# Typed pass of a graph network: 16 of 52 edge columns per chunk fetched by one-hot products on TensorE

**Profiler page.** How to read it: one execution, slowest core, us unless ns; L and a number is a source line. 1 busy time by engine, 2 the same in 40 slices (tenths; PEclk the granted TensorE clock), 3 DMA queues, 4 the chain that set the end, 5 groups by cost and what they waited for, 6 DMA issues and landing times. The chain is left out here.

```text
span 26718.7 us, 418371 instructions
## 1 busy us (share of the span) xinstructions
PE 18136.9 (68%) x155012; PEld 14838.1 (56%) x155012; DVE 15651.6 (59%) x40197; ACT 1451.1 (5%) x3069; POOL 19126.0 (72%) x17828
## 2 busy tenths in 40 slices
PE   0788959999679996999939898898898922000000
PEld 0677734444368885877728888888888820000000
DVE  3688866666658885777736666766667624111111
ACT  0000000000000000000001111111111100000000
POOL 1777757777657775777746888888888863777776
PEclk9999969999879997999969999999999955555555
DMA  4222212222211111111112323223232234111111
GB/s 79 66 72 72 71 41 43 46 48 46 41 32 37 37 38 32 31 32 32 32 19 34 40 36 40 35 36 40 36 39 37 36 20 127 21 21 22 22 21 17
DMA packets 1707131, 1084.72 MB, mean 41 GB/s; under 512 B 1291532, under 2 KB 1565932, under 8 KB 1672140
## 3 DMA queue, kind: packets, MB, share of 16 engines
q0 software_dynamic: 934304, 199.11, 13.0%
q1 hardware_dynamic: 661867, 435.33, 6.8%
q10 hardware_dynamic: 110016, 437.07, 4.2%
HBM read 607.13 MB, written 462.62 MB: 40 GB/s over the span
## 5 line engine op out<-in xcount | busy, mean ns | idle before, releaser
L2018 POOL DMA_INDIRECT bysrc<-sheaf_e_toadd,sheaf_e_torow x3224 | 5170.6, 1604 | 1319.9 <-issue 769.4
L2257 PE MATMUL sheaf_e_found<-sheaf_e_parts,sheaf_e_lowhot 128*128 128x238 bf16 x46872 | 5278.2, 273 | 972.0 <-DVE sheaf_e_lowhot L2069 500.9
L867 PE MATMUL gat_e_found<-gat_e_parts,gat_e_lowhot 128*128 128x266 bf16 (+1 forms) x36456 | 5581.8, 315 | 412.2 <-DVE gat_e_rows L836 257.8
L940 POOL DMA_INDIRECT gat_e_rows<-att_t,gat_e_index x4712 | 4476.8, 950 | 1461.7 <-issue 1433.3
L2257 PEld LDWEIGHTS sheaf_e_found<-sheaf_e_parts,sheaf_e_lowhot 128*128 128x128 bf16 x46872 | 4690.4, 102 | 1405.5 <-issue 587.6
L690 POOL DMA_INDIRECT rgcn_e_rows<-rel_t,rgcn_e_index x4464 | 4220.2, 945 | 1490.7 <-issue 1356.3
L867 PEld LDWEIGHTS gat_e_found<-gat_e_parts,gat_e_lowhot 128*128 128x128 bf16 x36456 | 3591.3, 99 | 2402.3 <-DVE gat_e_rows L836 282.1
L1748 PEld LDWEIGHTS rgcn_e_found<-rgcn_e_parts,rgcn_e_lowhot 128*128 128x128 bf16 x41664 | 4071.6, 100 | 409.9 <-issue 326.4
L1748 PE MATMUL rgcn_e_found<-rgcn_e_parts,rgcn_e_lowhot 128*128 128x224 bf16 x41664 | 4267.4, 266 | 6.5 <-DVE rgcn_e_lowhot L1601 6.4
L690 POOL DMA_INDIRECT typed_e_rows<-typed_t,typed_e_index x3224 | 3043.4, 944 | 995.9 <-issue 982.3
L2609 DVE TENSOR_TENSOR typed_e_weightp<-typed_e_weight,typed_e_rows 128x52 f32<-128x52 f32 x62 | 17.1, 276 | 3533.7 <-DMA typed_e_rows<-typed_t,typed_e_index 3533.7
(11 more groups left out here) (457 smaller groups left out, 16764.2 us busy)
## 6 DMA issues: line engine op xcount, KB each, us to landing
sheaf_e_allsrc<-src_d ACTq DMA_DIRECT2D x62, 1664.0 KB
sumsatt<-gat_e_sums ACTq DMA_DIRECT2D x62, 1404.0 KB
gat_e_rows<-att_t,gat_e_index POOLq DMA_INDIRECT x4712
typed_t<-typed_p_y SPq DMA_DIRECT2D x98, 765.0 KB
rgcn_e_rows<-rel_t,rgcn_e_index POOLq DMA_INDIRECT x4464
sheaf_e_low<-low_d SPq DMA_DIRECT2D x62, 1152.0 KB
sumsatt<-gat_e_sums ACTq DMA_DIRECT2D x62, 1092.0 KB
rgcn_e_low<-low_d SPq DMA_DIRECT2D x124, 512.0 KB
```

The lines of the kernel that those rows point to most:

```text
L867: last = pe.matmul(self.found_ps[n % 2][:, c, 0:self.width * NHI], hot[:, k, col * P:(col + 1) * P], self.table.column(part, k), start=par ...
L940: pool.indirect_dma_start(rows_t[a.k][:, j, :], None, table, rows(index[a.k][:, j:j + 1]))\
L2018: pool.indirect_dma_start(g.by_src[k][r], rows(to_row[k][:, j:j + 1]), to_add[k][:, j, 0:FD], None, compute_op=ALU.add).then_inc(summed[k] ...
L2257: last = pe.matmul(found_ps[n % 2][:, c, 0:W * NHI], hot[:, k, col * P:(col + 1) * P], short.column(part, k), start=part == 0 and k == 0, ...
```

**Old kernel.**

- time, median of 3 runs: 26726.21 us
- profiled execution: its own time / its span: 26720.43 us / 26718.7 us
- busy over the span: PE, DVE, POOL: 68%, 59%, 72%
- typed pass: start of its first and last gather: 22498.7 us, 26523.4 us
- 22400 to 26400 us: PE, DVE, POOL busy: 15.32, 476.82, 2961.66 us
- 22400 to 26400 us: granted TensorE clock: 0.50
- 600 to 4000 us (mostly the pass of the first attention layer): PE, DVE, POOL busy: 2686.65, 2552.60, 2407.97 us
- 600 to 4000 us: granted TensorE clock: 0.91

**Task.**

```python
def _L3_gnn_ref(h, he, Ws, Wa, weight, w_comp, src, dst, rel_type):
    ...
    W_rel = jnp.matmul(w_comp, V).reshape(num_rels, in_dim, out_dim)   # 90 x 16 x 16
    h_src = h[src]
    z_src = h_src @ Ws.T
    z_dst = h[dst] @ Ws.T
    z_e = he @ Ws.T
    e = jnp.concatenate([z_src, z_e, z_dst], axis=1) @ Wa.T
    msg = jnp.einsum('ei,eio->eo', h_src, W_rel[rel_type]) * e
    h_out = jax.ops.segment_sum(msg, dst, num_segments=n_nodes)
    return h_out
```

**Modification.** For the last 16 columns of each chunk the typed pass no longer gathers the ready product. TensorE fetches the source's row of h and its weight share (17 words) as in the other passes: a one-hot of the node's low part, 128 edges x 896, against a table kept in SBUF in three bf16 parts, 21 matmuls per column, and VectorE picks one of 14 high parts (`take`). A second one-hot, of the edge's type, times the 90 matrices in three bf16 parts, 3 matmuls of 256 columns per edge column, gives each edge its matrix in PSUM (`look`); VectorE multiplies it with the row of h and reduces (`apply`). GpSimd gathers the other 36 columns. VectorE's work on the chunk before is laid between the eight fetches of a chunk, two columns each. The type's table of edges is loaded by column and broadcast to all partitions. The new code, blank lines left out:

```diff
+class TypedFinder(Finder):
+    def __init__(self, s, g, sources, columns, types):
+        super().__init__(s, g, sources, FD + 1, columns, 256)
+        self.type_rows = [s.sb(f"types{k}", [P, columns * P], I32) for k in range(2)]
+        self.type_hot = [s.sb(f"typehot{k}", [P, QC * P], BF16) for k in range(2)]
+        self.kinds = s.sb("kinds", [P, 3, FD, FD], BF16)
+        self.mapped = s.sb("mapped", [P, 2, FD, FD])
+        self.kind_ps = [s.ps(f"kindp{k}", [P, 2, FD, FD]) for k in range(2)]
+        self.type_in = [s.sem(f"types_in{k}") for k in range(2)]
+        self.kinds_in, self.kinds_ready, self.looked, self.applied = (
+            s.sem(n) for n in ("kinds_in", "kinds_ready", "looked", "applied"))
+        self.type_v = types.rearrange("(c m) o -> c (m o)", m=J * P)
+    def split_kinds(self, dve, o, raw, rest):
+        dve.wait_ge(self.kinds_in, 16)
+        for n in range(3):
+            t = raw if n == 0 else rest
+            part = self.kinds[:, n, :, :].rearrange("p o i -> p i o")
+            o.link(dve.tensor_copy(part, t))
+            if n < 2:
+                o.link(dve.tensor_tensor(rest, t, part, ALU.subtract))
+        dve.sem_inc(self.kinds_ready, 1)
+    def load(self, sp, a, fresh):
+        super().load(sp, a, fresh)
+        sp.dma_start(self.type_rows[a.k][:, :], self.type_v[bass.ds(a.c, 1), self.first_col * P:J * P]
+                     .rearrange("o m -> (o m)").partition_broadcast(P)).then_inc(self.type_in[a.k], 16)
+    def build_low(self, dve, a, q, fresh=False):
+        if q == 0:
+            dve.wait_ge(self.type_in[a.k], a.turn * 16 + 16)
+        if not fresh:
+            dve.wait_ge(self.looked, 2 * (a.c * self.groups + q) - 2)
+        dve.tensor_scalar(self.type_hot[(a.k * self.groups + q) % 2][:, :],
+                          self.type_rows[a.k][:, q * QC * P:(q + 1) * QC * P], self.g.lane_f[:, :], None, ALU.is_equal)
+        super().build_low(dve, a, q, fresh)
+    def look(self, pe, a, n, first=False):
+        H = a.c * self.halves + n
+        if not (first and n < 2):
+            pe.wait_ge(self.applied, H - 1)
+        hot = self.type_hot[(a.k * self.groups + n // 2) % 2]
+        for c in range(2):
+            col = (n % 2) * 2 + c
+            for part in range(3):
+                last = pe.matmul(self.kind_ps[n % 2][:, c, :, :].rearrange("p o i -> p (o i)"),
+                                 hot[:, col * P:(col + 1) * P],
+                                 self.kinds[:, part, :, :].rearrange("p o i -> p (o i)"), start=part == 0,
+                                 stop=part == 2)
+        last.then_inc(self.looked, 1)
+    def apply(self, dve, o, a, n, rows_t, fresh=False):
+        H = a.c * self.halves + n
+        j = self.first_col + 2 * n
+        if not fresh:
+            dve.wait_ge(self.applied, H)
+        dve.wait_ge(self.taken, H + 1)
+        dve.wait_ge(self.looked, H + 1)
+        o.link(dve.tensor_tensor(self.mapped[:, :, :, :], self.kind_ps[n % 2][:, :, :, :],
+                                 rows_t[a.k][:, j:j + 2, 0:FD].unsqueeze(2).to_broadcast([P, 2, FD, FD]), ALU.mult))
+        dve.tensor_reduce(rows_t[a.k][:, j:j + 2, 0:FD], self.mapped[:, :, :, :], AX.X, ALU.add)\
+            .then_inc(self.applied, 1)
...
-        b = EdgeBuffers(s, g, FD + 1, g.idx90_d, [by_edge(g.keep_t), by_edge(expand), attr], FD)
...
+                def gather(a, fresh=False):
+                    if not fresh:
+                        pool.wait_ge(rows_used, a.c - 1)
+                    pool.wait_ge(index_in[a.k], a.turn * 16 + 16)
+                    pool.sem_inc(g.gate, 1)
+                    for j in range(JG):
+                        pool.indirect_dma_start(rows_t[a.k][:, j, :], None, table, rows(index[a.k][:, j:j + 1]))\
+                            .then_inc(gathered[a.k], 16)
+                for k in range(2):
+                    gather(At(0, k), fresh=True)
+                with pool.Fori(1, NCH // 2) as i:
+                    for k in range(2):
+                        gather(At(i, k))
             @block.vector
...
+                def begin(o, a):
+                    i, k = a.turn, a.k
+                    at = attr_in[k]
+                    dve.wait_ge(edges_in[k], i * 48 + 48)
+                    o.link(dve.tensor_copy(keep_ps, keep_in[k][:, :]))
+                    scan_sum(dve, dst_part[k][:, :], keep_ps, dst_in[k][:, :], dst_part[1 - k][:, J - 1:J])
+                    o.link(dve.tensor_tensor(at[:, :, :], at[:, :, :],
+                                             attr_ps.unsqueeze(1).to_broadcast([P, J, FD]), ALU.mult))
+                def weigh(o, a):
+                    k = a.k
+                    o.link(dve.tensor_reduce(weight[:, :], attr_in[k][:, :, :], AX.X, ALU.add))
+                    o.link(dve.tensor_tensor(weight[:, :], weight[:, :], dst_part[k][:, :], ALU.add))
+                def scale(o, a):
+                    i, k = a.turn, a.k
+                    dve.wait_ge(gathered[k], i * (16 * JG) + 16 * JG)
+                    dve.wait_ge(f.applied, a.c * f.halves + f.halves)
+                    o.link(dve.tensor_tensor(weight_ps, weight[:, :], rows_t[k][:, :, FD], ALU.add))
+                    o.link(dve.tensor_tensor(scaled[:, :, :], rows_t[k][:, :, 0:FD],
+                                             weight_ps.unsqueeze(2).to_broadcast([P, J, FD]), ALU.mult))
+                    dve.sem_inc(rows_used, 1)
+                def add_up(o, a, step):
+                    k = a.k
+                    if step == 3 and not a.is_first():
+                        dve.wait_ge(stored[k], a.turn * 16)
+                    steps = last_step - 2
+                    for c in range((step - 3) * FD // steps, (step - 2) * FD // steps):
+                        last = scan_sum(dve, sums[k][:, :, c], keep_ps, scaled[:, :, c],
+                                        sums[1 - k][:, J - 1, c:c + 1])
+                    if step == last_step:
+                        o.link(last)
+                        dve.sem_inc(done, 1)
+                def turn(o, a, fetches=True, first=False, last=False):
+                    old = a.prev()
+                    for n in range(f.halves):
+                        if fetches:
+                            f.fetch(dve, o, a, n, rows_t, first, last)
+                        elif n == 0:
+                            f.take(dve, o, old, last_step, rows_t)
+                        if fetches and n > 1:
+                            f.apply(dve, o, a, n - 2, rows_t, fresh=first and n == 2)
+                        if not first and n < 2:
+                            f.apply(dve, o, old, last_step - 1 + n, rows_t)
+                        if n == 0 and fetches and not first:
+                            f.spread_high(dve, o, a)
+                        if first:
+                            continue
+                        if n == 0:
+                            begin(o, old)
+                        elif n == 1:
+                            weigh(o, old)
+                        elif n == 2:
+                            scale(o, old)
+                        else:
+                            add_up(o, old, n)
+                f.build_low(dve, At(0, 0), 0, fresh=True)
+                f.spread_high(dve, o, At(0, 0))
+                turn(o, At(0, 0), first=True)
+                turn(o, At(0, 1))
+                turn(o, At(1, 0))
+                base, per = o.n, 2 * (2 * f.halves + 8)
+                with dve.Fori(1, NCH // 2 - 1) as i:
+                    o = Order(dve, dve_o, (i - 1) * per + base)
+                    turn(o, At(i, 1))
+                    turn(o, At(i + 1, 0))
+                    assert o.n == per, (o.n, per)
+                o = Order(dve, dve_o, (NCH // 2 - 2) * per + base)
+                turn(o, At(NCH // 2 - 1, 1), last=True)
+                turn(o, At(NCH // 2, 0), fetches=False)
+            @block.tensor
+            def _(pe):
+                pe.wait_ge(f.table.ready, 1)
+                pe.wait_ge(f.kinds_ready, 1)
+                def turn(a, first=False):
+                    for n in range(f.halves):
+                        f.find(pe, a, n, first)
+                        f.look(pe, a, n, first)
+                turn(At(0, 0), first=True)
+                turn(At(0, 1))
+                with pe.Fori(1, NCH // 2) as i:
                     for k in range(2):
...
@@ typed_layer
-        typed_attention_pass(nc, g, "typed_e", table.rearrange("n (r c) -> (n r) c", c=FD + 1),
-                             g.expand["typed"], a.attr, attr_w[:, :], g.sums["typed"])
+        typed_attention_pass(nc, g, "typed_e", 16, [g.h[:, :, :], parts[:, :, 0:1]],
+                             table.rearrange("n (r c) -> (n r) c", c=FD + 1), g.expand["typed"], a.type90_t, a.attr,
+                             attr_w[:, :], g.sums["typed"])
```

(95 more changed lines are left out.)

**Forecast.** The prediction took GpSimd's gather issue to bound the typed pass before and after: 26726 - 1243 for dropped gathers + 40 for start and end, about 25530 us; it predicted 25535 us, range 25475 to 25730 us.

**Effect.** Change in run time: -4.5%.

The changed kernel takes 25526.0 us (median of 8 runs, 25516.03 to 25544.55) beside 26738.85 us of the kernel before in the same sets of runs (median of 8): the ratio is 0.9547, 95% interval 0.9537 to 0.9558, 1213 us less. The forecast was 25535 us. The profiled execution has a span of 25552.0 us.

A forecast was written before the change was run, and what follows sets the result against it.

The forecast's parts named there:

- the 992 gathers that GpSimd no longer issues: Typed pass: dropping 16 of 52 gathers a chunk at 1.25 us each saves 1243 us if GpSimd stays the limit.
- bound by GpSimd's issue: Typed pass before: 3224 gathers, nearly all issue, 1.25 us each, 65 us a chunk, while VectorE waits 3533.7 us for rows.
- the added work fits into a chunk's 45 us: Typed pass after: the added TensorE and VectorE work must fit into GpSimd's 45 us a chunk; all three lie at 40-45 us.
- TensorE was put at 42 us a chunk: Typed pass: 336 matmuls of 238 columns and 48 of 256, at the attention pass's 0.453 ns a column, take 42 us.
- VectorE was put at 40 us: Typed pass, a chunk: one-hots, takes, applies, scans, weights and scaling on VectorE together take 40 us.
- GpSimd would still set the pace: Typed pass after: GpSimd should remain the limit at 45 us a chunk, with little slack.
- the look-up, queued behind a build of one-hots: Typed pass: look n waits for apply n-2 behind a low build, and may cost TensorE some microseconds a chunk.
- Start and end: Typed pass: its start and end add about 40 us to the time.
- The strongest way to a slower kernel: Typed pass: TensorE's clock stays at 0.50, 384 matmuls take about 84 us a chunk, time about 27900 us; given little chance.

**Why the prediction was right, and where it was not.**

The main cause of the result is the 992 gathers that GpSimd no longer issues. At 1.25 us each, busy and issue together, they are 1243 us; the kernel became 1213 us faster, and the kernel before with just these gathers left out, and nothing in their place, ran at 0.953 of its time (0.9514 to 0.9546) against 0.9547 (0.9537 to 0.9558) for the whole change. The gathers that stay have the same pace as before, 1.25 us.

Point by point:

- That the typed pass was bound by GpSimd's issue, and that an issue costs 1.25 us, was right. With the 16 columns' gathers left out of the kernel before, VectorE still waited for rows and the saving was that of the gathers.
- That the added work fits into a chunk's 45 us was right. TensorE was put at 42 us a chunk from the attention pass's cost per column; it is busy 2585.6 us of the pass, 41.7 us a chunk. (Its two groups of matmuls, 2282.3 and 425.9 us, add up to 43.7 us a chunk, since the records of one group overlap those of the next.) VectorE was put at 40 us; it is about 38 us (335.41 us busy of 400, at 45.3 us a chunk).
- That GpSimd would still set the pace is the step that failed. The prediction compared the engines' own work, TensorE's 42 and VectorE's 40 us with GpSimd's 45, and left out of the comparison the microseconds that it said TensorE might wait. In the changed kernel TensorE's 41.7 us of work and its 3.6 us of waits for the product with the type's matrix make 45.3 us a chunk, and that is the pace of the pass ((25354.4 - 22550.8) / 495 fetches x 8, first to last selection). VectorE waits 0.0 us for gathered rows, and with half of the remaining gathers taken out the ratio moved only from 0.9547 to 0.9542. The pace is set by the chain between TensorE and VectorE: a fetch of two columns, its selection, the next one-hots, the product with the type's matrix, and the look-up that waits for that product. Doing that product ahead of the one-hots took 117 us off the kernel with half of the gathers.
- That the time came out right in spite of this was luck: the chain takes about 45.3 us a chunk and GpSimd's issue 45.1. With the matrices left out, VectorE waited 538.5 us for rows and the pass was GpSimd's again, about 30 us shorter by the ratios, which the intervals do not separate from zero. Each limit hides what the other costs: halving the gathers alone moved the ratio by 0.0005, the better order alone by 0.0014 (to 0.9533), both within the intervals, and the two together by 0.0047, from 0.9547 to 0.950.
- That the look-up, queued behind a build of one-hots, could cost TensorE some microseconds a chunk was right in size: 220.6 us over 62 chunks, 3.6 us each. Most of it has a cause that the prediction did not have: VectorE's loop stops twice at each of its turns, 165 us in all, and 28 of TensorE's 215 waits, 140.1 of 220.5 us, come right behind the second of these stops (4.82 us at the turn near 24040 us). With VectorE's loop unrolled twice, in the kernel with half of the gathers and the product ahead of the one-hots, the ratio fell from 0.950 to 0.9467.
- Start and end were put at 40 us; the measured saving of 1213 us is 30 us short of the 1243, so the size was right. Where it went is seen in the profiled executions only roughly, as they lie 1167 us apart and not 1213. From the first gather to the last scan the typed pass shrank from 4031.9 us (22498.7 to 26530.6) to 2849.1 us (22516.1 to 25365.2), by 1183 us, so 60 us of the 1243 went missing in the pass: 26.5 us of GpSimd's waits for VectorE, 23 us of a longer tail (from the last gather to the last scan 30.3 us instead of 7.2), and the rest mostly a slightly longer gather (1.2515 us instead of 1.2487 us, busy and issue). The pass also begins 17 us later.
- The strongest way to a slower kernel, a TensorE clock that stays at its lower level of 1.2 GHz, did not happen: the granted clock is 0.91 in the first 184 us of the pass and 0.96 to 0.97 after that, where it was 0.50 before. Its price was put too high: 42 us a chunk at 0.91 is 42 x 0.91 / 0.50 = 76 us at 0.50 by the clocks alone, not 84, and the time about 27450 us and not 27900; this is an estimate, as no run shows it.

**What to carry to other kernels.**

When work moves from the engine that bounds a stage to idle ones, add up each engine's time per turn from rows of a similar stage, and add to it what the engine must wait for another one. Here GpSimd's 45.1 us met TensorE's 41.7 us of work and 3.6 us of waits, while VectorE had 38 us of work. Where such sums meet, the saving can be expected to stop; that moving still more columns would not pay was not run. Then read who waits at the meeting point: VectorE never waited for the gathers and GpSimd little for VectorE (26.5 us), which meant two limits at the same height, and only both changes together gave clearly more: the better order took 117 us off the kernel with half of the gathers, and 37 us, inside the intervals, with all of them. In a chain over two engines, do first what the other engine waits for, and look at the turns of a long loop for idle time that nothing releases.

**What the runs showed of the hardware.**

VectorE's loop of two chunks stops at each turn with no wait on a semaphore to explain it: 3.7 us before the first selection and about 2 us some instructions later (3.4 us with the product ahead of the one-hots), 28 times each, as often as the loop jumps back. The queue that loads instructions tells why this is likely the loading of code. Its packets between 22700 and 25100 us, in the changed kernel and in the one without the matrices, whose loop is shorter and has only 2.7 us of such stops:

```profile
q14 instruction: 131, 1.07, 0.1%
```

```profile
q14 instruction: 1, 0.01, 0.0%
```

Unrolling the loop twice, so that it jumps back 13 times instead of 28, brought the stops from 56 to 26 and the time down by about 90 us. The packets fell less, from 136 to 96 in the same 2400 us. The Trainium skill, page "Runtime: NRT & Kernel Launch", section "Instruction fetch mechanics", says that instructions are fetched ahead only in sequence and that a taken branch to code outside the window held has to wait for a fetch by DMA. The stops at the jumps and the packets agree with it; that the packets are VectorE's, and how long a loop may be before it stops, was not shown here.

Such a stop costs TensorE more than the wait. In the changed kernel's timeline its groups of 6 and of 42 matmuls before and after the wait are

```profile
24033.30 0.82 PE L2618 MATMUL typed_e_kindp<-typed_e_kinds,typed_e_typehot 128*128 128x256 bf16 x6
24033.96 4.51 PE L867 MATMUL typed_e_found<-typed_e_parts,typed_e_lowhot 128*128 128x238 bf16 x42
24043.29 1.46 PE L2618 MATMUL typed_e_kindp<-typed_e_kinds,typed_e_typehot 128*128 128x256 bf16 x6 [4.82 <-DVE typed_e_rows L2634]
24044.54 5.31 PE L867 MATMUL typed_e_found<-typed_e_parts,typed_e_lowhot 128*128 128x238 bf16 x42
```

and the granted clock (third number from the end) of the stretches before and after it, with the columns as above:

```profile
24033.00:24038.00 5.00, 5.00 (x51) 4.67 (x49) 1.82 (x4) 0.00 (x0) 3.78 (x5) 1.00 0.85 277
24043.20:24044.60 1.40, 1.31 (x7) 0.94 (x8) 1.11 (x5) 0.00 (x0) 0.99 (x1) 0.50 0.09 6
24044.60:24047.00 2.40, 2.40 (x17) 1.97 (x16) 2.14 (x4) 0.00 (x0) 1.89 (x2) 0.67 0.13 7
24047.00:24050.00 3.00, 3.00 (x31) 2.82 (x29) 2.35 (x5) 0.00 (x0) 2.25 (x3) 1.00 0.08 6
```

After the 4.82 us without work the clock is at its lower level of 1.2 GHz (0.50) and then back at 1.00, and the same 48 matmuls take 1.44 us longer (1.46 + 5.31 beside 0.82 + 4.51 us).
